# Token parts and history rows in halves of 256 columns, in consecutive steps of a recurrence

## The diff under test

Each token part and each history row is done on VectorE in two operations of 256 columns, in two consecutive steps, the second waiting for the first by a semaphore of its own (`tok_half`, `xo_half`). `tok_ready` and `xo_ready`, on which TensorE and the stores wait, are given by the second half. The normalisation's pieces begin at step 5 of a chunk and no longer at 4, since step 4 now has a half of a history row. `FW` is 256.

```diff
-            NORM_AT = 4
+            NORM_AT = 5
...
-                def give_rows(c, e):
+                def split_half(n, k, half, into):
+
+                    cols = slice(half * FW, half * FW + FW)
+                    count = n * KD + (k + 1 - 2 * KD)
+                    if half == 0:
+                        dve.wait_ge(tok_hi_ready, n * KD + (k + 1))
+                    else:
+                        dve.wait_ge(tok_half, count)
+                    nc.vector.scalar_tensor_tensor(into[1][:, k, cols], turn[:, cols], 0.0, into[0][:, k, cols],
+                                                   ALU.max, ALU.subtract).then_inc((tok_half, tok_ready)[half], 1)
+
+                def give_half(c, e, half):
                     j = ROWS_OF[e]
-                    dve.wait_ge(xc_in[j], (c + 1) * 16)
-                    dve.wait_ge(x1_out, c * (16 * JT) + (16 * e + DMA_START))
-                    dve.wait_ge(rows_ps_ready, c * JT + (e + 1))
-                    nc.vector.scalar_tensor_tensor(xo[:, j, :], turn, INV_S2, xc[:, j, :],
-                                                   ALU.mult, ALU.add).then_inc(xo_ready, 1)
+                    cols = slice(half * FW, half * FW + FW)
+                    if half == 0:
+                        dve.wait_ge(xc_in[j], (c + 1) * 16)
+                        dve.wait_ge(x1_out, c * (16 * JT) + (16 * e + DMA_START))
+                        dve.wait_ge(rows_ps_ready, c * JT + (e + 1))
+                    else:
+                        dve.wait_ge(xo_half, c * JT + (e + 1))
+                    nc.vector.scalar_tensor_tensor(xo[:, j, cols], turn[:, cols], INV_S2, xc[:, j, cols],
+                                                   ALU.mult, ALU.add).then_inc((xo_half, xo_ready)[half], 1)
...
                         for t, k in TOK_AT.items():
-                            work[t + 3] = lambda k=k: split_tokens(pair * 2 + (a + 2), k, tok[a], turn)
+                            for half in range(2):
+                                work[t + 3 + half] = lambda k=k, half=half: split_half(pair * 2 + (a + 2), k, half, tok[a])
                         for e, t in enumerate(ROWS_AT):
-                            work[t + 2] = lambda e=e: give_rows(pair * 2 + a, e)
+                            for half in range(2):
+                                work[t + 2 + half] = lambda e=e, half=half: give_half(pair * 2 + a, e, half)
...
-                give_rows(NCH, 0)
+                give_half(NCH, 0, 0)
+                give_half(NCH, 0, 1)
```

More of the change, by code:

```diff
@@ L185, in build @@
             rows_ps_ready, xo_ready = sem("rows_ps_ready"), sem("xo_ready")
+            tok_half, xo_half = sem("tok_half"), sem("xo_half")
             chain = sem("chain")
```

## What the kernel has to compute

```python
def step(memory, token):
    h = jnp.concatenate([token, memory], axis=-1)
    h = jax.nn.gelu(h @ W1.T + b1, approximate=False)
    proposed = h @ W2.T + b2
    g = jax.nn.sigmoid(proposed)
    memory = memory * (1.0 - g) + proposed * g
    return (memory, memory)
...
h = jnp.maximum(_layernorm(x, axis=-1), 0.0)
x = x + _L0_gnn_ref(h, adj, L0_gnn_b1, L0_gnn_W2, L0_gnn_b2)
```

## The kernel as it stood

| | |
|---|---|
| median of 3 runs | 6393.89 us |
| the profiled execution | 6394.48 us, span 6392.4 us |
| TensorE, VectorE, ScalarE, GpSimd busy | 5694.2, 4749.3, 2586.8, 233.1 us |
| granted clock of TensorE | 0.993 of full speed |
| a step without a piece, from one sum of the product's first half to the next (1004.24 to 1008.81) | 4.57 us |
| the step with the chunk's first history row (1008.81 to 1013.73) | 4.92 us |
| the steps with the second and third history row (1087.10 to 1091.92, 1160.68 to 1165.50) | 4.82 us each |
| steps with a token part (1105.61 to 1110.27, 1142.31 to 1146.96) | 4.66, 4.65 us |
| the step with the last token part (1179.20 to 1183.85), and up to the next sum (1188.61) | 4.65, 4.76 us |

### One profiled run, no edit

One profiled execution on the slowest core, in us unless ns is written; L12 is line 12 of the kernel. 1 busy time (PEld: TensorE's weight loads), 2 busy tenths in 40 slices (PEclk: granted clock), 3 DMA queues, 4 the chain that ended last, 5 costly groups with the idle time before them and its releaser, 6 DMA issues. The chain is left out here.

```text
span 6392.4 us, 347301 instructions
## 1 busy us (share of the span) xinstructions
PE 5694.2 (89%) x146116; PEld 4664.9 (73%) x146116; DVE 4749.3 (74%) x26632; ACT 2586.8 (40%) x11322; POOL 233.1 (4%) x1037
## 2 busy tenths in 40 slices
PE   7888888888888888888888888888888999999999
PEld 5888788878878887888788788878885555555555
DVE  7777778777878777787778787777775676555667
ACT  3444444444444444444444444444443333333333
POOL 0000000000000000000000000000000000000000
PEclk9999999999999999999999999999999999999999
DMA  2000000000000000000000000000001111011011
GB/s 97 11 17 11 18 21 11 17 11 17 11 21 11 17 11 18 11 21 18 11 17 11 18 11 21 11 18 11 17 11 55 35 41 34 31 34 37 27 41 37
DMA packets 66456, 143.30 MB, mean 22 GB/s; under 512 B 8448, under 2 KB 8448, under 8 KB 64896
## 3 DMA queue, kind: packets, MB, share of 16 engines
q1 hardware_dynamic: 64896, 120.88, 6.2%
HBM read 87.04 MB, written 33.82 MB: 19 GB/s over the span
## 5 line engine op out<-in xcount | busy, mean ns | idle before, releaser
L629 PE MATMUL psum<-mem,w1m_hi 128*128 128x48 bf16 (+1 forms) x32768 | 1845.5, 179 | 515.0 <-DVE mem L398 488.5
L629 PEld LDWEIGHTS psum<-mem,w1m_hi 128*128 128x128 f16 x32768 | 1725.2, 95 | 707.1 <-DVE mem L398 679.2
L629 PEld LDWEIGHTS psum<-hid,w2t_hi 128*128 128x128 f16 x32768 | 1756.3, 96 | 213.2 <-DVE hid L573 212.2
L629 PE MATMUL psum<-hid,w2t_hi 128*128 128x48 bf16 (+1 forms) x32768 | 1870.6, 180 | 35.2 <-DVE hid L573 5.6
L629 PE MATMUL psum<-hid,w2t_lo 128*128 128x48 bf16 (+1 forms) x32768 | 1855.7, 178 | 1.2 <-issue 1.1
L629 PE MATMUL psum<-mem,w1m_lo 128*128 128x48 bf16 (+1 forms) x32768 | 1830.5, 178 | 0.0
L629 PEld LDWEIGHTS psum<-hid,w2t_lo 128*128 128x128 f16 x32768 | 1776.8, 96 | 1.0 <-issue 1.0
L629 PEld LDWEIGHTS psum<-mem,w1m_lo 128*128 128x128 f16 x32768 | 1747.4, 96 | 0.0
L338 ACT ACTIVATE hid<-pre_sum 128x16 f32<-128x16 f32 x4096 | 851.3, 216 | 1140.7 <-DVE pre_sum L566 1140.7
L573 DVE TENSOR_TENSOR hid<-hid 128x16 f32<-128x16 f32 x8192 | 1089.3, 171 | 149.7 <-DVE hid L573 11.0
L566 DVE TENSOR_REDUCE pre_sum<-psum 128x16 f32<-128x64 f32 x4096 | 862.2, 223 | 388.6 <-PE psum L629 388.5
(11 more groups left out here) (216 smaller groups left out, 6794.0 us busy)
## 6 DMA issues: line engine op xcount, KB each, us to landing
xa<-in_x SPq DMA_DIRECT2D x72, 256.0 KB, 4.3
rows_l<-x SPq DMA_DIRECT2D x72, 256.0 KB, 4.6
xc<-in_x SPq DMA_DIRECT2D x68, 256.0 KB, 3.8
x<-xo SPq DMA_DIRECT2D x65, 256.0 KB, 2.9
xr<-x SPq DMA_DIRECT2D x64, 256.0 KB, 2.7
out<-o SPq DMA_DIRECT2D x64, 256.0 KB, 2.0
adj_sb<-in_adj SPq DMA_DIRECT2D x1, 4096.0 KB, 15.9
adj_m<-in_adj SPq DMA_DIRECT2D x1, 4096.0 KB, 15.3
```

The lines of the kernel that those rows point to most:

```text
L629: last = nc.tensor.matmul(banks[m // per][:, at:at + W], w[i][:, k, m * P:(m + 1) * P], moving, start=first and m % per == 0 and i == 0, s ...
```

## Expected

Each of 1,024 recurrence steps was taken as bound by one chain through TensorE, VectorE and ScalarE. Removing overhangs saves 1.46 us less 0.1 us per chunk, times 16 chunks 22 us, giving 6372 us, range 6364 to 6383 us.

## On the chip

About level: a run takes 0.47% less time than it did.

The changed kernel takes 6369.15 us (median of 5 runs, 6359.13 to 6383.18) beside 6397.55 us for the kernel before (5 runs, 6393.76 to 6399.6): a ratio of 0.9953, 95% interval 0.9943 to 0.9964. That is 28.4 us less by the medians, and the ratio says 0.47% faster.

The account below looks back on a forecast made before the run.

Parts of the forecast that it names:

- VectorE's wait ahead of the product's sum is room for free work, and only the overhang is paid: In recurrence steps, VectorE idles 0.46 us before summing the second layer's product; work there delays the chain only by its overrun.
- a half takes 0.46 us: On VectorE, one 256-column half of a row or token part should take about 0.46 us, estimated from 4-column and 512-column operations.
- The added busy time: VectorE's extra work from splitting, about 0.17 us for each pair of halves, was to lie in its idle time.
- the second halves, the added waits and the bank's next user cost nothing: Second halves wait only for work long done; three waits make row halves 0.16 to 0.3 us late; the bank's user comes later.
- The slower case: Both halves run late behind register arithmetic for new waits, each costing 0.3 us or more: about 6410 us; chance of slower 0.03.
- moving the normalisation changes nothing: In the recurrence, starting the normalisation one step later was to change no step's content.
- the rest of the kernel is untouched: Outside the steps with row halves, token halves and normalisation, nothing was expected to change.
- the 3 us held open for the last token part: Its step has 0.19 us more behind the sum, between a table function and the scan; halving might save 3 us more.

## Looking back

### Why the prediction was right, and which term it lacked

The main cause of the gain is that no step has an operation left on VectorE that overhangs the wait for the second layer's product, save 0.09 us at each chunk's first history row. The 64 steps with a history row went from 309.9 to 293.6 us, and the 64 token steps lost 5.3 us of overhang: 21.6 of the 30.5 us by which the recurrence became shorter. The other part is not the work but its place in the program: VectorE halts at places of its program that lie multiples of 128 instructions apart, and where such a place fell on an instruction that the chain of the step waits for, in four of every 128 steps of the kernel before, this cost 9.2 us in all. The change moved the places onto instructions that little or nothing waits for.

- That VectorE's wait ahead of the product's sum is room for free work, and only the overhang is paid, was right. It was foreseen as 0.35 and 0.25 us for a row and 0.09 us for a token part, less 0.1 us for each chunk's first row half, or 22 us; measured 16.3 + 5.3 = 21.6 us. With both halves in the same step the kernel took 6414.32 us beside 6393.85 us for the kernel before, slower by a ratio of 1.0039, so spreading over two steps carries the gain and not the width of 256.
- That a half takes 0.46 us was close: 0.48 us for rows, 0.42 us for token parts. The added busy time was foreseen as 0.17 us for each pair; it was 0.21 us for a row and 0.16 us for a token part.
- That the second halves, the added waits and the bank's next user cost nothing was right: the second row half ended 0.06 us ahead of the sum, and steps with a second half took 4.57 us. The slower case, about 6410 us with both halves late by 0.3 us, did not occur. Its time is what one such delay in each of the eight places of a chunk gives (16 x (2.4 - 1.46) = 15 us); two in each would have given 53 us.
- That moving the normalisation changes nothing held for the cost of its pieces: with the move alone the kernel took 6392.54 us beside 6393.85 us, no difference beyond noise. It did not hold for the places of the halts: two of them no longer fell on the last rest of the hidden state (steps of 4.92 and 4.95 us became 4.59 and 4.77 us), and two other steps grew by 0.3 and 0.2 us.
- What failed is the step "the rest of the kernel is untouched", with the 3 us held open for the last token part. The sum had no term for halts. One showed in the rows that were read, as 0.19 us in the last token part's step, but it was not asked whether it recurs elsewhere; halts that made their steps 0.35 us longer stood in three more of every 128 steps. They cost 9.2 us more before than after, and one new one cost 0.7 us after, so the missing term is about 8.5 us. Those 0.19 us did vanish, as the prediction held possible, but not because of the halving: they vanished too when 8 idle instructions were put ahead of the loop with the token part left whole (4.85 to 4.65 us). Two runs show this term. The kernel before with 8 idle memsets (writes to a tile that nobody reads) ahead of its loop lost the halts in all four steps, 4.92 to 4.57 us in one that has no row or token part, with the loop unchanged. The changed kernel with 5 of them got halts in six steps, 4.57 to 4.92 us in one that holds no piece, and its recurrence rose from 4706.9 to 4728.2 us.
- The two terms, 21.6 and 8.5 us, make all but 0.4 us of the recurrence's 30.5 us. The rest is a balance of steps that varied from pass to pass, by about 2 us up and 2 us down; their cause is open. The profiled execution as a whole gained 23.4 us of span, since the later stage took 6.8 us longer at a granted clock of 0.98 and not 0.99, and the start 0.4 us. By the medians it was 28.4 us. The length of that later stage varied over all kernels that were profiled (1538.4 to 1552.9 us), so a figure for the change finer than some us comes from the recurrence alone.
- That the measured 6369.15 us came out 2.9 us from the forecast of 6372 us is in part luck. The recurrence became 30.5 us shorter and not 22 us, while the later stage of the profiled execution was longer, and the median of the kernel before, over five runs, is 6397.55 us and not the 6393.89 us from which the forecast was subtracted.

### What to carry to other kernels

In a chain of equal steps, find the engine's idle time ahead of its last wait, and cut side work to fit into it, over more steps: a cut adds to busy time (0.21 us for each row and 0.16 us for each token part here), but nothing to the chain as long as both parts fit. Before a small difference is credited to an edit, compare the lengths of all steps at equal positions, those that the edit leaves alone too: a step that changes there can tell of instruction placement, and a few idle instructions ahead of the loop test it. Here such placement alone was worth up to 21.3 us, nearly as much as the edit. Both halves must not go into one step, which cost 0.25 us a row here.

### What the runs showed of the hardware

- VectorE halted for 0.3 to 0.46 us at the same instruction in each of the 8 passes of the recurrence's loop, at program numbers 57 behind a multiple of 128 in all eight kernels here. Where that fell on the last rest of the hidden state, for which TensorE waits, the step took 0.35 us more; ahead of the first of the two scans that make the new memory 0.2 us; ahead of a product's second sum 0.08 us; at most of the places nothing. The Trainium skill ("Runtime: NRT & Kernel Launch", Instruction fetch mechanics) says that an engine's instruction memory is refilled in blocks of 256 instructions and that crossing a block is mostly hidden. Here the distance is 128 (instructions 441 and 569 both had a halt), and it was not hidden. That instruction loading is the cause was not shown, only that the halt keeps to the program number.
- Idle instructions ahead of the loop, which leave the loop's work as it is, moved the recurrence by -4.9 us (8 of them, in the kernel before) and by +21.3 us (5 of them, in the changed kernel).
- With both halves in one step, TensorE's granted clock fell to 0.69 for one step behind a row step of 5.18 us, in which TensorE was busy for 4.04 us. The step behind the chunk's first row was slow in this way in 8 of 16 chunks, and the step behind a later row, of 5.07 us, in 12 of 48 cases; each cost 0.4 to 0.5 us. In the kernel before and in the changed kernel no step but those at the edges of the passes had a lower clock, and the longest such step took 4.95 us before. No sharp border shows: with the rows alone in halves the clock fell behind one step of 5.00 us and one of 4.93 us, and with the token parts alone behind one of 4.92 us, while other steps of these lengths were followed by none.
